# Message sums of the fourth layer: stored transposed one-hots, the edge weight folded into the one-hots, and one row tile in eight picked by TensorE

## The chip, the cores and the metric

The kernel runs on one core of one Trainium2 chip. The metric is the device time of one execution in microseconds, the median of several runs.

## The reference

A graph network of four layers on 3,125 nodes and 100,000 edges, sorted by destination, 128 features. The change lies in the fourth layer:

```python
src_f = x[src_idx]
dst_f = x[dst_idx]
ew = edge_weight[:, None]
msg_in = jnp.concatenate([src_f, dst_f, ew], axis=-1)
h = jax.nn.silu(msg_in @ mW1 + mb1)
messages = (h @ mW2 + mb2) * ew
aggregated = jax.ops.segment_sum(messages, dst_idx, num_segments=num_nodes)
```

The kernel multiplies by the two node blocks of mW1 once for each node, not for each edge, and by mW2 after the sum. For each edge there remain a gathered row of the source, a spread row of the destination, the edge weight's share, the silu, and the weighted sum by destination.

## The kernel before

Nodes lie in 25 windows of 125, edges in 800 tiles of 125, and four tiles make a quad. A team is a quad seen by one window of destinations; 200 quads give 224 teams. GpSimd gathers source rows from DRAM, one indirect DMA for each tile, into a ring of 20 quads; SyncE passes on a quad when its rows are in and frees its place when the last team of it has been added. For each team ScalarE widens stored bf16 one-hots to f32, TensorE transposes them (with the edge weight as a 126th row), ScalarE copies the transpose back, TensorE spreads the destinations' rows by it, VectorE adds the gathered rows, ScalarE applies silu, VectorE multiplies by the edge weight, TensorE sums by destination in f32, and VectorE adds to the accumulator. Teams overlap through double buffers. The attention layers before it already have every fourth quad's last tile picked by TensorE (a one-hot over all nodes, times the rows in SBUF, stored to DRAM and fetched into the ring).

Of the kernel before, what the change touches and what calls it, by code (L numbers as in the profile page):

```python
# [6 lines left out]
F32 = mybir.dt.float32  # L7
# [44 lines left out]
PICKS = QUADS // PICK  # L52
CUTS = ((0, 9), (9, 17), (17, WIN))
# [516 lines left out]
def pass_quads(sp, g, now, staged, rows_in, here, kept, step_done, held, fetch=None, fetched=(), fetching=None):  # L570
# [78 lines left out]
def attention(nc, g, table, xl, xr, ft, att, own_att, own_logit):  # L649
# [4 lines left out]
    with Scope(nc) as sc:  # L654
# [53 lines left out]
        @block.gpsimd  # L708
        def _(pool):
            gather_quads(pool, table, rows, now, held_up, staged, kept, rows_in, picks=True)  # L710

        @block.sync
        def _(sp):
# [5 lines left out]
            pass_quads(sp, g, now, staged, rows_in, here, kept, weighted, HELD, fetch, fetched, fetching)  # L719
# [420 lines left out]
def message_sums(nc, g, table, own):  # L1140
# [3 lines left out]
    width = D + 1  # L1144
    with Scope(nc) as sc:
# [10 lines left out]
        sums = sc.ps("sums", [P, 2, 512])  # L1156
        kept, here = sc.sem("kept"), sc.sem("here")
        names = ("held_up", "acc_clear", "made", "weighed", "turned", "copied", "spread", "added", "active", "tailed", "weighted", "summed", "accd")
        held_up, acc_clear, made, weighed, turned, copied, spread, added, active, tailed, weighted, summed, accd = (sc.sem(x) for x in names)
        rows_in = [sc.sem(f"rows_in{q}") for q in range(RING)]  # L1160
        staged = [sc.sem(f"staged{n}") for n in range(STAGES)]
        hot_in = [sc.sem(f"hot_in{q}") for q in range(AHEAD)]
        block = sc.block()

        @block.gpsimd
        def _(pool):
            gather_quads(pool, table, rows, now, held_up, staged, kept, rows_in)

        @block.sync
        def _(sp):  # L1170
            pass_quads(sp, g, now, staged, rows_in, here, kept, added, HALF)

        @block.scalar
        def _(act):
            begin(act, made, copied, active)
# [5 lines left out]
            def widen(k, m, q):  # L1181
                act.wait_ge(hot_in[q], landed(m))
                act.wait_ge(summed, after(k, AHEAD))
                act.copy(onehot[:, q, :, 0:P], hot[:, q, :].rearrange("p (j n) -> p j n", n=P)).then_inc(made, 1)

            def copy_turned(k, p):
                act.wait_ge(turned, after(k))
                act.wait_ge(spread, after(k, 2))
                act.activation(onehot_t[:, p, :], turn[:, p, 0:HALF * P], ACT.Identity).then_inc(copied, 1)

            def apply(k, p):
                act.wait_ge(added, after(k))
                act.wait_ge(weighted, after(k, 2))
                act.activation(hidden[:, p, :, :], z[:, p, :, :], ACT.Silu).then_inc(active, 1)

            for q in range(AHEAD):
                load_hot(q, q)
            for q in range(2):
                widen(q, 0, q)
            copy_turned(0, 0)  # L1200
            rounds = TEAMS // AHEAD
            with act.Fori(0, rounds - 1) as i:
                for q in range(AHEAD):
                    k = AHEAD * i + q
                    copy_turned(k + 1, 1 - q % 2)
                    widen(k + 2, i + (q + 2) // AHEAD, (q + 2) % AHEAD)
                    load_hot(k + AHEAD, q)
                    apply(k, q % 2)
            for q in range(AHEAD):
                k = TEAMS - AHEAD + q  # L1210
                copy_turned(k + 1, 1 - q % 2)
                widen(k + 2, rounds - 1, (q + 2) % AHEAD)
                apply(k, q % 2)

        @block.tensor
        def _(pe):
            begin(pe, turned, spread, summed)

            def turn_rows(k, q):
                pe.wait_ge(made, after(k))  # L1220
                pe.wait_ge(weighed, after(k))
                pe.wait_ge(copied, after(k, 2))
                for j in range(HALF):
                    ins = pe.transpose(turn[:, q % 2, j * P:(j + 1) * P], onehot[:, q, j, :], g.ident[0:P, 0:P])  # L1224
                ins.then_inc(turned, 1)

            def spread_rows(k, p):
                w = window_of(pe, g, k)
                pe.wait_ge(copied, after(k))
                pe.wait_ge(added, after(k, 2))  # L1230
                for j in range(HALF):
                    ins = pe.matmul(zp[:, p, j, :], onehot_t[:, p, j * P:(j + 1) * P],  # L1232
                                    own[:, bass.ds(w, 1), :].rearrange("p w f -> p (w f)"), start=True, stop=True)
                ins.then_inc(spread, 1)

            def sum_team(k, q):
                pe.wait_ge(tailed, after(k))
                pe.wait_ge(weighted, after(k))
# [5 lines left out]
            def team(k, q):  # L1244
                spread_rows(k, q % 2)
                turn_rows(k + 2, (q + 2) % AHEAD)
                if not (isinstance(k, int) and k == 0):
                    sum_team(k - 1, (q - 1) % AHEAD)

            turn_rows(0, 0)  # L1250
            turn_rows(1, 1)
            for q in range(AHEAD):
                team(q, q)
            with pe.Fori(1, TEAMS // AHEAD) as i:
                for q in range(AHEAD):
                    team(AHEAD * i + q, q)
# [3 lines left out]
        def _(dve):  # L1260
            begin(dve, weighed, added, tailed, weighted, accd)
            dve.memset(g.acc[:, :, :], 0.0).then_inc(acc_clear, 1)
            dve.wait_ge(acc_clear, 1)
# [12 lines left out]
            def add_team(k, p):  # L1276
                w = window_of(dve, g, k)
# [5 lines left out]
            def team(i, q, quad, slot):  # L1283
                k, p = AHEAD * i + q, q % 2
                first = isinstance(k, int)
                if not (first and k < 1):
                    weigh(k - 1, 1 - p)
# [4 lines left out]
                weigh_rows(k + 2, (q + 2) % AHEAD)  # L1292
                if not (first and k < 2):
                    add_team(k - 2, p)

            def teams(i):
                quads, slots = step_quads(nc, dve, g, AHEAD * i)
                for q in range(AHEAD):
                    team(i, q, quads[q], slots[q])

            weigh_rows(0, 0)
            weigh_rows(1, 1)
            teams(0)
            with dve.Fori(1, TEAMS // AHEAD) as i:
                teams(i)
            weigh(TEAMS - 1, 1)
            add_team(TEAMS - 2, 0)
            add_team(TEAMS - 1, 1)

# [579 lines left out]
def prepare(nc, g, sc, src, dst, edge_weight, x, nodes):  # L1889
# [26 lines left out]
    g.picked_src = nc.dram_tensor("picked_src", (PICKS + PER, P), F16, kind="Internal").ap()  # L1916
# [833 lines left out]
```

## Time and profile before

| what | value |
|---|---|
| time, median of 3 runs | 6442.91 us (6442.69 to 6443.1) |
| span of the profiled execution | 6442.7 us |
| gathers of the fourth layer, first to last start | 5142.6 to 6372.9 us |
| TensorE matmul busy over the span | 4709.2 us (73%) |
| VectorE busy | 3974.3 us (62%) |
| GpSimd busy | 3813.2 us (59%) |
| ScalarE busy | 1606.0 us (25%) |

The shares are means over stages with different limits. The stage that the change is about is the last fifth of the span; slices 33 to 40 of the page hold it, where 1 slice is 161 us:

```
PE   7868874888888748888887488888872666565565
DVE  8988126777777567777775777777757433333335
ACT  4764110111111111111111111111111144444443
POOL 0000002788777827887887278878770088888884
PEclk 9999995999999879999998799999985777777777
```

### The profile page before, as it was taken

To read this page: it belongs to the slowest core of one execution; us is meant where nothing else is said; L and a number is where in the kernel's file an instruction comes from. 1 tells how busy PE (TensorE), PEld (TensorE's weight loads), DVE (VectorE), ACT (ScalarE), POOL (GpSimd) and SP (SyncE) were. 2 spreads that over 40 slices of the span, in tenths; PEclk is the share of its full clock that TensorE was granted. 3 is DMA by queue.
4 is the path that set the end of the run, shared out by engine and by line. 5 is a ranking of instruction groups with operands and counts; after the bars stand their busy time and mean duration, and the time that the engine had idled before them with its cause. 6 is when DMAs were issued, how large, how long until landed. Compare 5 with 4: busy or idle time off the path is not lost. (4 is left out here: it accounts for less than half of the span.)

```text
span 6442.7 us, 137676 instructions
## 1 busy us (share of the span) xinstructions
PE 4709.2 (73%) x35731; PEld 4164.9 (65%) x35732; DVE 3974.3 (62%) x9254; ACT 1606.0 (25%) x3395; POOL 3813.2 (59%) x3122
## 2 busy tenths in 40 slices
PE   7868874888888748888887488888872666565565
PEld 5765333778888637788876377788762555555554
DVE  8988126777777567777775777777757433333335
ACT  4764110111111111111111111111111144444443
POOL 0000002788777827887887278878770088888884
PEclk9999995999999879999998799999985777777777
DMA  6863441333333323333333233333331122222221
GB/s 162 219 172 119 123 122 46 86 100 100 101 97 99 99 69 87 99 100 100 101 100 96 68 91 100 97 101 101 101 104 37 46 65 65 66 65 65 66 65 46
DMA packets 640443, 603.39 MB, mean 94 GB/s; under 512 B 245197, under 2 KB 579099, under 8 KB 639527
## 3 DMA queue, kind: packets, MB, share of 16 engines
q0 software_dynamic: 248480, 231.25, 16.0%
q10 hardware_dynamic: 234095, 211.99, 11.4%
q1 hardware_dynamic: 157719, 158.28, 9.3%
q8 instruction: 80, 1.31, 0.1%
q14 instruction: 69, 0.56, 0.0%
HBM read 498.50 MB, written 99.35 MB: 93 GB/s over the span
## 5 line engine op out<-in xcount | busy, mean ns | idle before, releaser
L566 POOL DMA_INDIRECT rows<-row_table,now x2250 | 2792.2, 1241 | 1601.6 <-issue 1511.9
L566 POOL DMA_INDIRECT rows<-node_table,now x800 | 987.9, 1235 | 566.4 <-issue 566.4
L867 PE MATMUL sums<-both,hot 125*125 125x137 f32 x5376 | 802.9, 295 | 169.9 <-DVE both L1013 127.2
L867 PEld LDWEIGHTS sums<-both,hot 125*125 125x125 f32 x5376 | 764.7, 199 | 251.0 <-issue 185.8
L998 DVE SCALAR_TENSOR_TENSOR z<-zp,own 125x512 f32<-125x512 f32 x672 | 463.8, 690 | 651.6 <-PE zp L856 646.0
L856 PE MATMUL zp<-rows,ident 125*125 x2700 | 780.9, 414 | 63.0 <-SPq L591 62.8
L853 PE MATMUL zp<-parts,hot_t 125*125 x8100 | 628.5, 228 | 230.1 <-issue 182.2
L875 PE MATMUL turn<-xr,ft 125*125 125x132 f32 x5700 | 744.5, 288 | 68.4 <-DVE ft L967 67.1
L740 ACT CAST hot<-hot 125x500 f32<-125x500 bf16 x672 | 408.7, 608 | 1466.1 <-PE sums L867 696.2
L875 PEld LDWEIGHTS turn<-xr,ft 125*125 125x125 f32 x5700 | 720.5, 200 | 73.5 <-DVE ft L967 69.7
L853 PEld LDWEIGHTS zp<-parts,hot_t 125*125 125x125 bf16 x8100 | 587.5, 140 | 268.2 <-issue 265.9
L967 DVE TENSOR_TENSOR ft<-turn,nodes 125x1000 f32<-125x1000 f32 (+1 forms) x450 | 559.4, 1244 | 98.3 <-ACT turn L750 50.0
L856 PEld LDWEIGHTS zp<-rows,ident 125*125 125x125 f32 x2700 | 471.1, 195 | 120.9 <-issue 68.6
L1291 DVE TENSOR_TENSOR z<-zp,rows 125x512 f32<-125x512 f32 x224 | 155.0, 692 | 622.7 <-SPq L591 505.3
L1224 PE MATMUL turn<-ident,onehot 125*126 125x125 f32 x904 | 178.8, 333 | 485.0 <-issue 469.2
L1013 DVE TENSOR_TENSOR both<-rows,xl 125x512 f32 (+1 forms) x672 | 461.0, 686 | 96.2 <-PE sums L867 90.2
L1224 PEld LDWEIGHTS turn<-ident,onehot 125*126 125x126 f32 x904 | 117.7, 168 | 529.2 <-issue 511.6
L1002 DVE TENSOR_REDUCE both<-z 125x16 f32<-125x512 f32 x672 | 456.9, 680 | 1.6
L1241 PE MATMUL sums<-values,onehot 125*125 125x129 f32 x1792 | 330.4, 346 | 0.0
L1232 PE MATMUL zp<-pb,onehot_t 126*125 x1792 | 321.2, 338 | 2.7 <-issue 0.2
L1516 DVE TENSOR_SCALAR hot<-nodes,both 125x522 bf16<-125x522 f16 x896 | 315.8, 418 | 5.9 <-PE bank L1555 5.6
L1555 PE MATMUL bank<-hot,hot_dst 125*125 125x261 bf16 x1792 | 261.4, 291 | 69.4 <-ACT counts L1592 29.3
(457 smaller groups left out, 6014.5 us busy)
## 6 DMA issues: line engine op xcount, KB each, us to landing
hot<-hots ACTq DMA_DIRECT2D x896, 122.1 KB
hot_t<-hots_t ACTq DMA_DIRECT2D x678, 122.1 KB
counts<-pairs SPq DMA_DIRECT2D x55, 685.1 KB
rows<-row_table,now POOLq DMA_INDIRECT x2250, 3.7
spread_slots<-slot_table POOLq DMA_DIRECT2D x56, 488.3 KB, 5.7
hots_t<-hot_t SPq DMA_DIRECT2D x112, 218.8 KB
hots<-hot_dst SPq DMA_DIRECT2D x112, 218.8 KB
pairs<-cells SPq DMA_DIRECT2D x25, 685.1 KB
```

The source lines that it names most:

```text
L566: pool.indirect_dma_start(rows[:, q, j, :], None, table, bass.IndirectOffsetOnAxis(ap=now[:, n, lane + j:lane + j + 1], axis=0)).then_inc( ...
L740: act.copy(hot32[:, q % 2, :], hot[:, q, :]).then_inc(made, 1)
L853: pe.matmul(zp[:, p, j, 0:ROW], hot_t[:, q, j * P:(j + 1) * P], own[part], start=part == 0 and j % 2 == 0, stop=False, skip_group_check=True)
L856: ins = pe.matmul(zp[:, p, 2 * half:2 * half + 2, 0:ROW], g.ident[0:P, 0:P], rows[:, bass.ds(at, 1), 2 * half:2 * half + 2, :].rearrange(" ...
L867: ins = pe.matmul(sums[:, p, 0:ACCW], hot32[:, p, j * P:(j + 1) * P], values[:, p, j, :], start=j == 0, stop=j == HALF - 1)
L875: ins = pe.matmul(bank, hot_n[:, w, :], xr[:, w, :], start=w == 0, stop=w == WIN - 1)
L967: dve.tensor_tensor(hot_n[:, lo:hi, :], src, each(nodes[:, lo:hi], P), ALU.is_equal).then_inc(noded, 1)
L998: dve.scalar_tensor_tensor(out=z[:, p, :, :], in0=zp[:, p, :, 0:D], scalar=0.0, in1=rows_of(own_att, HALF), op0=ALU.max, op1=ALU.mult).the ...
L1002: dve.tensor_reduce(bent[:, p, :, :], z[:, p, :, :].rearrange("p j (h c) -> p j h c", h=HEADS), AX_X, ALU.add).then_inc(reduced, 1)
L1013: dve.tensor_tensor(values[:, q % 2, :, 0:D].rearrange("p j (h c) -> p j h c", h=HEADS), rows[:, bass.ds(at, 1), :, 0:D].rearrange("p a j ...
L1232: ins = pe.matmul(zp[:, p, j, :], onehot_t[:, p, j * P:(j + 1) * P], own[:, bass.ds(w, 1), :].rearrange("p w f -> p (w f)"), start=True, s ...
L1241: ins = pe.matmul(sums[:, q % 2, 0:width], onehot[:, q, j, 0:P], values[:, q % 2, j, :], start=j == 0, stop=j == HALF - 1)
```

## The change

Every second quad leaves its last tile out of the gather, so GpSimd issues 700 indirect DMAs in the layer instead of 800. Those 100 tiles are picked by TensorE: VectorE compares the source numbers with the node numbers into a bf16 one-hot over 25 windows, TensorE runs 25 bf16 matmuls of 384 columns (three bf16 parts of the rows side by side), VectorE adds the three parts, ScalarE stores the rows to DRAM, and SyncE fetches them into the ring. The transposes of each team and the copies of them are gone: the stored transposed bf16 one-hots are loaded, with three rows of bf16 parts of the edge weight, and the spread is 12 bf16 matmuls (three parts of the destinations' rows) instead of 4 in f32. ScalarE widens the one-hots tile by tile with the edge weight as scale, in place of one copy for a team, and VectorE's multiplication by the edge weight and its two small copies are gone. At the layer's start VectorE cuts the two node tables into three bf16 parts. The first stage of the kernel stores the edge weight's parts and the source numbers; the other layers compute as before. The core of the diff:

```diff
+PICKED = tuple(range(PICK - 1, RING, PICK))
+EVERY = 2
+MORE = QUADS // EVERY
+OFTEN = tuple(range(EVERY - 1, RING, EVERY))
+SET = AHEAD
+SETS = MORE // SET
...
-def by_engine(q, picks):
-
-    return picks and q % PICK == PICK - 1
-
-
-def gather_quads(pool, table, rows, now, held_up, staged, kept, rows_in, picks=False):
+def gather_quads(pool, table, rows, now, held_up, staged, kept, rows_in, picks=()):
...
-            for j in range(HALF - 1 if by_engine(q, picks) else HALF):
+            for j in range(HALF - 1 if q in picks else HALF):
...
-            if fetch is not None and q % PICK == PICK - 3:
-                fetch(i, q + 2)
-            if by_engine(q, fetch is not None):
+            if q + lead in picks:
+                fetch(i, q + lead)
+            if q in picks:
                 hold(sp, rows_in[q], landed(i, HALF - 1), fetching)
-                sp.wait_ge(fetched[q // PICK], landed(i, len(PIECES)))
+                sp.wait_ge(fetched[picks.index(q)], landed(i, len(PIECES)))
...
+def message_sums(nc, g, table, at, pa, pb):
...
+    halves = ((0, 13), (13, WIN))
...
-        onehot = sc.sb("onehot", [P, AHEAD, HALF, P + 1])
-        onehot_t = sc.sb("onehot_t", [P + 1, 2, HALF * P])
-        z = sc.sb("z", [P, 2, HALF, D])
-        hidden = sc.sb("hidden", [P, 2, HALF, D])
-        values = sc.sb("values", [P, 2, HALF, width])
-        turn = sc.ps("turn", [P + 1, 2, 512])
+        hot_t = sc.sb("hot_t", [P + 3, AHEAD, HALF * P], BF16)
+        onehot = sc.sb("onehot", [P, AHEAD, HALF, P])
+        own_parts = sc.sb("own_parts", [P + 3, 3, WIN, D], BF16)
+        row_parts = sc.sb("row_parts", [P, WIN, 3, D], BF16)
+        left = at[:, N - FIVE * D:N].rearrange("p (w f) -> p w f", f=D)
+        nodes = sc.sb("nodes", [P, WIN])
+        srcs = sc.sb("srcs", [P, SET * P], F16)
+        hot_n = at.bitcast(BF16)[0:P, 0:WIN * P].rearrange("p (w e) -> p w e", e=P)
+        flat = pb[0:P, :, :].rearrange("p w f -> p (w f)")
+        places = (2 * HALF * D, 2 * HALF * width, 2 * D)
+        ends_at = [sum(places[:n + 1]) for n in range(len(places))]
+        z, values, picked = (flat[:, e - n:e] for n, e in zip(places, ends_at))
+        z = z.rearrange("p (a j f) -> p a j f", a=2, f=D)
+        values = values.rearrange("p (a j f) -> p a j f", a=2, f=width)
+        picked = picked.rearrange("p (a f) -> p a f", a=2)
         zp = sc.ps("zp", [P, 2, HALF, D])
         sums = sc.ps("sums", [P, 2, 512])
+        mixture = sc.ps("mixture", [P, 2, 512])
...
+            gather_quads(pool, table, rows, now, held_up, staged, kept, rows_in, OFTEN)
...
+            def fetch(i, q):
+                n = OFTEN.index(q)
+                sp.wait_ge(stored[n % 2], before(len(OFTEN) // 2 * i + n // 2 + 1, 16 * len(PIECES)))
+                wide(sp, rows[:, q, HALF - 1, :], g.more_rows[bass.ds(len(OFTEN) * i + n, 1), :, :].rearrange("a p f -> (a p) f"), fetched[n])
+
+            pass_quads(sp, g, now, staged, rows_in, here, kept, added, HALF, OFTEN, 1, fetch, fetched, fetching)
...
+            def load_spread(k, q, quad):
+                act.wait_ge(spread, after(k, AHEAD))
+                act.dma_start(hot_t[0:P, q, :], g.hots_t[bass.ds(k, 1), :, :].rearrange("a p n -> (a p) n")).then_inc(hot_t_in[q], 16)
+                act.dma_start(hot_t[P:P + 3, q, :], g.ew_rows[:, bass.ds(HALF * P * quad, HALF * P)]).then_inc(ew_in[q], 16)
...
-                act.copy(onehot[:, q, :, 0:P], hot[:, q, :].rearrange("p (j n) -> p j n", n=P)).then_inc(made, 1)
-
-            def copy_turned(k, p):
-                act.wait_ge(turned, after(k))
-                act.wait_ge(spread, after(k, 2))
-                act.activation(onehot_t[:, p, :], turn[:, p, 0:HALF * P], ACT.Identity).then_inc(copied, 1)
+                for j in range(HALF):
+                    ins = act.activation(onehot[:, q, j, :], hot[:, q, j * P:(j + 1) * P], ACT.Identity, scale=g.ew[:, bass.ds(HALF * k + j, 1)])
+                ins.then_inc(made, 1)
 
             def apply(k, p):
                 act.wait_ge(added, after(k))
-                act.wait_ge(weighted, after(k, 2))
-                act.activation(hidden[:, p, :, :], z[:, p, :, :], ACT.Silu).then_inc(active, 1)
-
+                act.wait_ge(summed, after(k, 2))
+                act.activation(values[:, p, :, 0:D], z[:, p, :, :], ACT.Silu).then_inc(active, 1)
...
+            def load_srcs(s):
+                act.dma_start(srcs[:, :], flat_srcs[bass.ds(SET * P * s, SET * P)].partition_broadcast(P)).then_inc(srcs_in, 16)
+
+            def lay(s):
+                act.wait_ge(srcs_in, landed(s))
+                if not (isinstance(s, int) and s == 0):
+                    act.wait_ge(noded, 2 * SET * s)
+                act.copy(spread_srcs[:, 0:SET * P], srcs[:, :]).then_inc(laid, 1)
...
+            def store_picked(t, p):
+                act.wait_ge(evicted, t + 1 + 2)
+                wide(act, g.more_rows[bass.ds(t, 1), :, :].rearrange("a p f -> (a p) f"), picked[:, p, :], stored[p])
...
+            def batch(b, storing=True, laying=True, loading=True, late=None, last=False):
+                for i in range(2):
+                    first = steps * b + AHEAD * i
+                    if not (last and i == 1):
+                        quads = four_quads(first + AHEAD - 1)
+                    for q in range(AHEAD):
+                        k, e = first + q, AHEAD * i + q
+                        apply(k, q % 2)
+                        if not (last and e >= steps - 3):
+                            load_spread(k + 3, (q + 3) % AHEAD, quads[q])
+                        if not (last and e >= steps - 2):
+                            widen(k + 2, 2 * b + i + (q + 2) // AHEAD, (q + 2) % AHEAD)
+                        if not (last and e >= steps - AHEAD):
+                            load_hot(k + AHEAD, q)
+                        if storing and e % 2:
+                            store_picked(SET * (b + 1) + e // 2 - 1, (e // 2 + 1) % 2)
+                        if late is not None and e == 1:
+                            store_picked(late, late % 2)
+                        if laying and e == steps - 2:
+                            lay(b + 2)
+                        if laying and loading and e == steps - 1:
+                            load_next(b + 3)
...
-            def turn_rows(k, q):
-                pe.wait_ge(made, after(k))
-                pe.wait_ge(weighed, after(k))
-                pe.wait_ge(copied, after(k, 2))
-                for j in range(HALF):
-                    ins = pe.transpose(turn[:, q % 2, j * P:(j + 1) * P], onehot[:, q, j, :], g.ident[0:P, 0:P])
-                ins.then_inc(turned, 1)
-
-            def spread_rows(k, p):
-                w = window_of(pe, g, k)
-                pe.wait_ge(copied, after(k))
+            begin(pe, spread, summed)
+            pe.sem_inc(mixed, 2)
+
+            def spread_rows(k, m, q, w):
+                p = q % 2
+                pe.wait_ge(hot_t_in[q], landed(m))
+                pe.wait_ge(ew_in[q], landed(m))
                 pe.wait_ge(added, after(k, 2))
                 for j in range(HALF):
-                    ins = pe.matmul(zp[:, p, j, :], onehot_t[:, p, j * P:(j + 1) * P],
-                                    own[:, bass.ds(w, 1), :].rearrange("p w f -> p (w f)"), start=True, stop=True)
+                    for part in range(3):
+                        ins = pe.matmul(zp[:, p, j, :], hot_t[:, q, j * P:(j + 1) * P], own_parts[:, part, bass.ds(w, 1), :].rearrange("p w f -> p (w f)"),
+                                        start=part == 0 and j == 0, stop=part == 2, skip_group_check=True)
                 ins.then_inc(spread, 1)
 
+            def pick(t, p, r):
+                lo, hi = halves[r]
+                pe.wait_ge(noded, 2 * t + r + 1)
+                if r == 0:
+                    pe.wait_ge(evicted, t + 1)
+                for w in range(lo, hi):
+                    ins = pe.matmul(mixture[:, p, 0:3 * D], hot_n[:, w, :], row_parts[:, w, :, :].rearrange("p k f -> p (k f)"), start=w == 0, stop=w == WIN - 1)
+                ins.then_inc(mixed, 1)
...
-                    ins = pe.matmul(sums[:, q % 2, 0:width], onehot[:, q, j, 0:P], values[:, q % 2, j, :], start=j == 0, stop=j == HALF - 1)
+                    ins = pe.matmul(sums[:, q % 2, 0:width], onehot[:, q, j, :], values[:, q % 2, j, :], start=j == 0, stop=j == HALF - 1)
...
+            def batch(b, first=False, picking=True, last=False):
+                for i in range(2):
+                    ws = windows_of(nc, pe, g, steps * b + AHEAD * i + 1)
+                    for q in range(AHEAD):
+                        k, e = steps * b + AHEAD * i + q, AHEAD * i + q
+                        if not (last and e == steps - 1):
+                            spread_rows(k + 1, 2 * b + i + (q + 1) // AHEAD, (q + 1) % AHEAD, ws[q])
+                        if picking:
+                            pick(SET * (b + 1) + e // 2, e // 2 % 2, e % 2)
+                        if not (first and e == 0):
+                            sum_team(k - 1, (q - 1) % AHEAD)
...
+            pe.wait_ge(rows_ready, 1)
+            for t in range(SET):
+                for r in range(2):
+                    pick(t, t % 2, r)
+            pe.wait_ge(own_ready, 1)
+            spread_rows(0, 0, 0, windows_of(nc, pe, g, 0, 2)[0])
...
+            for w in range(0, WIN, FIVE):
+                rest = pa[:, w:w + FIVE, :]
+                for k in range(3):
+                    link(dve.tensor_copy(row_parts[:, w:w + FIVE, k, :], rest))
+                    if k < 2:
+                        link(dve.tensor_tensor(left[0:P, :, :], rest, row_parts[:, w:w + FIVE, k, :], ALU.subtract))
+                    rest = left[0:P, :, :]
+            dve.sem_inc(rows_ready, 1)
...
+            def point(t, j, r):
+                lo, hi = halves[r]
+                dve.wait_ge(mixed, 2 * t + r + 1)
+                src = spread_srcs[:, j * P:(j + 1) * P].unsqueeze(1).broadcast_to([P, hi - lo, P])
+                dve.tensor_tensor(hot_n[:, lo:hi, :], src, each(nodes[:, lo:hi], P), ALU.is_equal).then_inc(noded, 1)
+
+            def evict(t, m, p):
+                dve.wait_ge(mixed, 2 * t + 4)
+                dve.wait_ge(stored[p], before(m, 16 * len(PIECES)))
+                dve.tensor_reduce(picked[:, p, :], mixture[:, p, 0:3 * D].rearrange("p (k f) -> p f k", k=3), AX_X, ALU.add).then_inc(evicted, 1)
+
+            dve.wait_ge(laid, 1)
+            for r in range(2):
+                point(0, 0, r)
+            for w in range(0, WIN, FIVE):
+                rest = pb[:, w:w + FIVE, :]
+                for k in range(3):
+                    link(dve.tensor_copy(own_parts[:, k, w:w + FIVE, :], rest))
+                    if k < 2:
+                        link(dve.tensor_tensor(left[:, :, :], rest, own_parts[:, k, w:w + FIVE, :], ALU.subtract))
+                    rest = left[:, :, :]
+            link(dve.memset(values[:, :, :, D:width], 1.0))
+            link(dve.memset(g.acc[:, :, :], 0.0))
+            dve.sem_inc(own_ready, 1)
+            for t in range(1, SET):
+                for r in range(2):
+                    point(t, t, r)
+                evict(t - 1, (t - 1) // 2, (t - 1) % 2)
+            dve.wait_ge(laid, 2)
+            point(SET, 0, 0)
...
-            def weigh_rows(k, q):
-                dve.wait_ge(summed, after(k, AHEAD))
-                dve.tensor_copy(onehot[:, q, :, P:P + 1], g.ew[:, bass.ds(HALF * k, HALF)].unsqueeze(2)).then_inc(weighed, 1)
-
-            def weigh(k, p):
-                s = bass.ds(HALF * k, HALF)
-                dve.wait_ge(summed, after(k, 2))
-                dve.wait_ge(active, after(k))
-                dve.tensor_tensor(values[:, p, :, 0:D], hidden[:, p, :, :], each(g.ew[:, s], D), ALU.mult).then_inc(weighted, 1)
-                dve.tensor_copy(values[:, p, :, D:width], g.ew[:, s].unsqueeze(2)).then_inc(tailed, 1)
...
+            def batch(b, first=False, pointing=True, more=True, evicting=True, late=None):
+                for i in range(2):
+                    k0 = steps * b + AHEAD * i
+                    quads, slots = step_quads(nc, dve, g, k0)
+                    if not (first and i == 0):
+                        ws = windows_of(nc, dve, g, k0 - 2)
+                    else:
+                        ws = (None, None, *windows_of(nc, dve, g, 0, 2))
+                    for q in range(AHEAD):
+                        k, e = k0 + q, AHEAD * i + q
+                        add_rows(k, q % 2, quads[q], slots[q])
+                        if pointing and e < steps - 1:
+                            point(SET * (b + 1) + (e + 1) // 2, (e + 1) // 2, (e + 1) % 2)
+                        elif pointing and more:
+                            dve.wait_ge(laid, b + 3)
+                            point(SET * (b + 2), 0, 0)
+                        if evicting and e % 2 == 0:
+                            t = e // 2 - 1
+                            evict(SET * (b + 1) + t, 2 * (b + 1) + t // 2, t % 2)
+                        if late is not None and e == 0:
+                            evict(late, late // 2, late % 2)
+                        if not (first and e < 2):
+                            add_team(k - 2, q % 2, ws[q])
...
+    g.more_src = nc.dram_tensor("more_src", (MORE, P), F16, kind="Internal").ap()
+    g.more_rows = nc.dram_tensor("more_rows", (MORE, P, D), F32, kind="Internal").ap()
+    g.ew_rows = nc.dram_tensor("ew_rows", (3, E), BF16, kind="Internal").ap()
...
+                sp.dma_start(g.more_src, src16[:, 1, :]).then_inc(kept, 16)
                 sp.wait_ge(tiled, 1)
                 sp.dma_start(g.tile_src, tile_src[:, :]).then_inc(kept, 16)
-                sp.wait_ge(kept, 16 * 3)
+                sp.wait_ge(ew_cut, 3)
+                for k in range(3):
+                    sp.dma_start(g.ew_rows[k, :].rearrange("(r l) -> r l", l=rlen), ew_parts[k][:, :]).then_inc(kept, 16)
+                sp.wait_ge(kept, 16 * 7)
...
+             + [(pb[P + k:P + k + 1, :, :], n3("mW1")[2 * D:2 * D + 1, :].unsqueeze(1).broadcast_to([1, WIN, D])) for k in range(3)]
...
-        message_sums(nc, g, table, pb)
+        message_sums(nc, g, table, at, pa, pb)
```

## Rows read from the trace of the kernel before

**Rows 1.** Windows by time: attention at 2600 us, then the fourth layer at 5900 us.

```profile
core 0: us, PE busy (x) PEld busy (x) DVE busy (x) ACT busy (x) POOL busy (x), PEclk, DMA share, GB/s
2600.00:2800.00 200.00, 172.46 (x1496) 161.26 (x1494) 147.00 (x309) 34.50 (x96) 160.66 (x130) 0.98 0.40 102
...
5900.00:6100.00 200.00, 122.54 (x739) 113.58 (x737) 69.70 (x183) 89.43 (x130) 160.36 (x131) 0.79 0.27 66
```

**Rows 2.** Groups of instructions, 5440 to 6443 us, the fourth layer (172 teams).

```profile
L566 POOL DMA_INDIRECT rows<-node_table,now x607 | 750.2, 1236 | 185.0 <-issue 185.0
L1241 PE MATMUL sums<-values,onehot 125*125 125x129 f32 x1384 | 250.4, 341 | 0.0
...
L1291 DVE TENSOR_TENSOR z<-zp,rows 125x512 f32<-125x512 f32 x172 | 119.0, 692 | 470.8 <-SPq L591 380.4 <-PE zp L1232 89.6
```

**Rows 3.** Groups of instructions, 2400 to 3000 us, an attention layer.

```profile
L867 PE MATMUL sums<-both,hot 125*125 125x137 f32 x784 | 114.5, 290 | 27.1 <-DVE both L1013 25.2 <-DVE acc L1021 1.9
...
L967 DVE TENSOR_TENSOR ft<-turn,nodes 125x1000 f32<-125x1000 f32 (+1 forms) x87 | 108.3, 1244 | 15.0 <-ACT turn L750 8.0 <-issue 5.6 <-PE turn L875 0.7
L853 PE MATMUL zp<-parts,hot_t 125*125 x1368 | 104.4, 226 | 31.1 <-issue 27.4 <-DVE both L1005 3.1 <-DMA hot_t<-hots_t 0.5
```

More of the change, by code:

```diff
@@ L564, in gather_quads, with pass_quads @@
             hold(pool, kept, RING * i + q + 1, held_up)
-            for j in range(HALF - 1 if by_engine(q, picks) else HALF):
+            for j in range(HALF - 1 if q in picks else HALF):
                 pool.indirect_dma_start(rows[:, q, j, :], None, table,
                                         bass.IndirectOffsetOnAxis(ap=now[:, n, lane + j:lane + j + 1], axis=0)).then_inc(rows_in[q], 16)
-def pass_quads(sp, g, now, staged, rows_in, here, kept, step_done, held, fetch=None, fetched=(), fetching=None):
+def pass_quads(sp, g, now, staged, rows_in, here, kept, step_done, held, picks, lead, fetch, fetched, fetching):
     def stage(n, group):
@@ L709, in _ @@
         def _(pool):
-            gather_quads(pool, table, rows, now, held_up, staged, kept, rows_in, picks=True)
+            gather_quads(pool, table, rows, now, held_up, staged, kept, rows_in, PICKED)
         @block.sync
@@ L717, in fetch @@
                 wide(sp, rows[:, q, HALF - 1, :], store[bass.ds(t, 1), :, :].rearrange("a p f -> (a p) f"), fetched[q // PICK])
-            pass_quads(sp, g, now, staged, rows_in, here, kept, weighted, HELD, fetch, fetched, fetching)
+            pass_quads(sp, g, now, staged, rows_in, here, kept, weighted, HELD, PICKED, 2, fetch, fetched, fetching)
             sp.wait_ge(mixed, len(CUTS) * (PICKS + 1))
@@ L1137, in _ @@
                 add_team(TEAMS - 2 + q, q + 2, ws[q])
-def message_sums(nc, g, table, own):
+def message_sums(nc, g, table, at, pa, pb):
     width = D + 1
+    halves = ((0, 13), (13, WIN))
+    steps = 2 * AHEAD
+    assert MORE == SET * SETS and SETS < TEAMS // steps - 2 and len(OFTEN) % 2 == 0 and 3 * D <= 512 and SET * P <= 512 and N <= 2 * (N - FIVE * D)
     with Scope(nc) as sc:
@@ L1155, in message_sums @@
+        z = z.rearrange("p (a j f) -> p a j f", a=2, f=D)
+        values = values.rearrange("p (a j f) -> p a j f", a=2, f=width)
+        picked = picked.rearrange("p (a f) -> p a f", a=2)
         zp = sc.ps("zp", [P, 2, HALF, D])
         sums = sc.ps("sums", [P, 2, 512])
+        mixture = sc.ps("mixture", [P, 2, 512])
+        spread_srcs = sc.ps("spread_srcs", [P, 512])
         kept, here = sc.sem("kept"), sc.sem("here")
-        names = ("held_up", "acc_clear", "made", "weighed", "turned", "copied", "spread", "added", "active", "tailed", "weighted", "summed", "accd")
@@ L1159, in message_sums @@
-        held_up, acc_clear, made, weighed, turned, copied, spread, added, active, tailed, weighted, summed, accd = (sc.sem(x) for x in names)
+        names = ("held_up", "step", "own_ready", "rows_ready", "made", "spread", "added", "active", "summed", "accd")
+        held_up, step, own_ready, rows_ready, made, spread, added, active, summed, accd = (sc.sem(x) for x in names)
+        srcs_in, laid, noded, mixed, evicted, fetching = (sc.sem(x) for x in ("srcs_in", "laid", "noded", "mixed", "evicted", "fetching"))
@@ L1160, in message_sums @@
+        stored = sc.sems("stored")
+        fetched = [sc.sem(f"fetched{n}") for n in range(len(OFTEN))]
         rows_in = [sc.sem(f"rows_in{q}") for q in range(RING)]
         staged = [sc.sem(f"staged{n}") for n in range(STAGES)]
-        hot_in = [sc.sem(f"hot_in{q}") for q in range(AHEAD)]
+        hot_in, hot_t_in, ew_in = ([sc.sem(f"{x}{q}") for q in range(AHEAD)] for x in ("hot_in", "hot_t_in", "ew_in"))
         block = sc.block()
+        batches = TEAMS // steps
         @block.gpsimd
@@ new lines, in lay, with load_next @@
+            def lay(s):
[3 more added lines that the diff above has]
+                act.copy(spread_srcs[:, 0:SET * P], srcs[:, :]).then_inc(laid, 1)
+            def load_next(s):
+                act.wait_ge(laid, s)
+                load_srcs(s)
+            def store_picked(t, p):
+                act.wait_ge(evicted, t + 1 + 2)
+                wide(act, g.more_rows[bass.ds(t, 1), :, :].rearrange("a p f -> (a p) f"), picked[:, p, :], stored[p])
@@ new lines, in four_quads @@
+            def four_quads(k):
+                return step_quads(nc, act, g, k)[0]
+            def batch(b, storing=True, laying=True, loading=True, late=None, last=False):
[20 more added lines that the diff above has]
+                            load_next(b + 3)
@@ L1196, in _ @@
+            load_srcs(0)
             for q in range(AHEAD):
                 load_hot(q, q)
+            quads = four_quads(0)
+            for q in range(3):
+                load_spread(q, q, quads[q])
+            lay(0)
+            load_next(1)
             for q in range(2):
                 widen(q, 0, q)
[L1200 to L1213, printed above, removed]
+            lay(1)
+            load_next(2)
+            for t in range(SET - 1):
+                store_picked(t, t % 2)
+            with act.Fori(0, SETS - 3) as b:
+                batch(b)
+            batch(SETS - 3, loading=False)
+            batch(SETS - 2, laying=False)
+            batch(SETS - 1, storing=False, laying=False, late=MORE - 1)
@@ L1215, in _ @@
+            with act.Fori(SETS, batches - 1) as b:
+                batch(b, storing=False, laying=False)
+            batch(batches - 1, storing=False, laying=False, last=True)
         @block.tensor
         def _(pe):
-            begin(pe, turned, spread, summed)
-            def turn_rows(k, q):
-                pe.wait_ge(made, after(k))
-                pe.wait_ge(weighed, after(k))
-                pe.wait_ge(copied, after(k, 2))
-                for j in range(HALF):
-                    ins = pe.transpose(turn[:, q % 2, j * P:(j + 1) * P], onehot[:, q, j, :], g.ident[0:P, 0:P])
-                ins.then_inc(turned, 1)
@@ L1238, in sum_team @@
-                pe.wait_ge(weighted, after(k))
+                pe.wait_ge(made, after(k))
+                pe.wait_ge(active, after(k))
                 pe.wait_ge(accd, after(k, 2))
                 for j in range(HALF):
-                    ins = pe.matmul(sums[:, q % 2, 0:width], onehot[:, q, j, 0:P], values[:, q % 2, j, :], start=j == 0, stop=j == HALF - 1)
+                    ins = pe.matmul(sums[:, q % 2, 0:width], onehot[:, q, j, :], values[:, q % 2, j, :], start=j == 0, stop=j == HALF - 1)
@@ L1242, in sum_team @@
                 ins.then_inc(summed, 1)
[L1244 to L1256, printed above, removed]
+            def batch(b, first=False, picking=True, last=False):
[9 more added lines that the diff above has]
+                            sum_team(k - 1, (q - 1) % AHEAD)
@@ new lines, in _ @@
+            pe.wait_ge(rows_ready, 1)
[4 more added lines that the diff above has]
+            spread_rows(0, 0, 0, windows_of(nc, pe, g, 0, 2)[0])
+            batch(0, first=True)
+            with pe.Fori(1, SETS - 1) as b:
+                batch(b)
+            with pe.Fori(SETS - 1, batches - 1) as b:
+                batch(b, picking=False)
+            batch(batches - 1, picking=False, last=True)
@@ L1276, in add_team @@
-            def add_team(k, p):
-                w = window_of(dve, g, k)
+            begin(dve, added, accd)
+            dve.sem_inc(evicted, 2)
+            link = Link(dve, step)
+            link(dve.tensor_scalar(nodes[:, :], g.iota[0:P, 0:WIN], float(P), g.lane[:, :], ALU.mult, ALU.add))
+            link(dve.tensor_scalar(nodes[:, :], nodes[:, :], float(-(N // 2)), None, ALU.add))
+            for w in range(0, WIN, FIVE):
[5 more added lines that the diff above has]
+                    rest = left[0:P, :, :]
@@ L1278, in add_team @@
+            link(dve.memset(g.acc[:, :, :], 0.0))
[6 more added lines that the diff above has]
+            point(SET, 0, 0)
+            def add_team(k, p, w):
                 dve.wait_ge(summed, after(k))
@@ L1281, in add_team, with add_rows @@
                 dve.tensor_tensor(row, row, sums[:, p:p + 1, 0:width], ALU.add).then_inc(accd, 1)
[L1283 to L1287, printed above, removed]
+            def add_rows(k, p, quad, slot):
                 dve.wait_ge(here, (quad & 255) + 1)
@@ L1291, in team @@
                 dve.tensor_tensor(z[:, p, :, :], zp[:, p, :, :], rows[:, bass.ds(slot, 1), :, :].rearrange("p a j f -> p (a j) f"), ALU.add).then_inc(added, 1)
[L1292 to L1308, printed above, removed]
+            def batch(b, first=False, pointing=True, more=True, evicting=True, late=None):
[21 more added lines that the diff above has]
+                            add_team(k - 2, q % 2, ws[q])
@@ L1311, in take_sums @@
+            batch(0, first=True)
+            with dve.Fori(1, SETS - 2) as b:
+                batch(b)
+            batch(SETS - 2, more=False)
+            batch(SETS - 1, pointing=False, evicting=False, late=MORE - 1)
+            with dve.Fori(SETS, batches) as b:
+                batch(b, pointing=False, evicting=False)
+            for k in range(TEAMS - 2, TEAMS):
+                add_team(k, k % 2, window_of(dve, g, k))
 def take_sums(dve, bank, chunks, plus, out, taken=None):
@@ L2578, in layer3 @@
         pa = sc.sb("pa", [P, WIN, D])
-        pb = sc.sb("pb", [P + 1, WIN, D])
+        pb = sc.sb("pb", [128, WIN, D])
         own = sc.sb("own", [P, WIN, D])
@@ L2593, in layer3 @@
                   (u1[:, :, :], n3("uW1").rearrange("(b i) o -> i b o", b=2)), (m2[:, :], n3("mW2")), (u2[:, :], n3("uW2")),
-                  (pb[P:P + 1, :, :], n3("mW1")[2 * D:2 * D + 1, :].unsqueeze(1).broadcast_to([1, WIN, D]))]
+                  ]
+             + [(pb[P + k:P + k + 1, :, :], n3("mW1")[2 * D:2 * D + 1, :].unsqueeze(1).broadcast_to([1, WIN, D])) for k in range(3)]
              + [(row[:, n, :], n3(v).partition_broadcast(P)) for n, v in enumerate(("mb1", "ub1", "ub2"))]
@@ L2717, in program @@
         layer0(nc, g, a, x, table, pairs)
-        prepare_runs(nc, g, sc)
-        if upto >= 2:
-            layer1(nc, g, a, x, rows)
+        g.acc = sc.sb("acc", [P, WIN, ACCW])
+        with Scope(nc) as runs:
+            prepare_runs(nc, g, runs)
+            if upto >= 2:
+                layer1(nc, g, a, x, rows)
         if upto >= 3:
```

11 lines of the change are left out of this document (3 added, 8 removed).

## Prediction

> In the fourth layer GpSimd sets the pace. It issues 131 gathers in 200 us [rows 1], each 1.24 us with 0.30 us before the next, 1.54 us in all, and waits for nothing but issue; VectorE's add waits mostly for SyncE, which waits for rows [rows 2]. Eight hundred gathers make 1233 us, 5.5 us for each of 224 teams. The change removes 100: 154 us. GpSimd keeps 1.54 us a gather beside the attention's picks too [rows 1], so I expect the same here, 1079 us, or 4.82 us a team.
>
> The others must keep that pace. TensorE drops the transposes. A team's f32 sum costs 1.46 us at granted clock 0.79 [rows 1, 2] and 1.17 us at 0.98; twelve bf16 spread matmuls take 0.92 us; half a pick, 12.5 matmuls of 384 columns, is at most 2.8 us by columns from the 132-column spread, 0.076 us each [rows 3]. I take 2.2. That is 4.3 us, at most 4.9, at a high clock, which a TensorE 86% busy had in attention [rows 1]. VectorE: 0.69 for the add [rows 2], about 1.9 for half a one-hot, scaled from 1.24 us for 1000 elements [rows 3], about 0.8 for the rest: 3.4 us. Both have slack. Cutting tables and the first pick delay the first team by some 60 us, which the ring covers and the last 24 teams, without picks, give back. I add 11 us for a late end and the extra stores in the first stage: 6443 - 154 + 11 = 6300 us.
>
> The strongest way to the other side: TensorE keeps clock 0.79 and, waiting in order for one-hots and sums, needs 5.8 us a team for 200 teams, 60 us at the start and 3 us for each of the last teams: 1292 us against 1233, or 6502 us in all.
>
> Range 6276 to 6375 us; faster 0.93, same 0.02, slower 0.05.

## The result, and the profile after

The changed kernel takes 6279.09 us (median of 4 runs, 6270.66 to 6287.83), before 6442.8 us: ratio 0.9748, 95% interval 0.9737 to 0.976, or 164 us less. Its profiled execution spans 6277.8 us. From its page, the busy digits of 40 slices (157 us each) and the gather's group; from slice 34 on TensorE's digit is mostly 8 and its clock's 9, where before they were 5 or 6 and 7:

```profile
PE   7878884788888756888888568888886348888875
...
PEclk9998996899999978999998779999998679999996
...
L567 POOL DMA_INDIRECT rows<-node_table,now x700 | 848.9, 1213 | 536.0 <-issue 531.7
```

The same group of the kernel before, over the whole span:

```profile
L566 POOL DMA_INDIRECT rows<-node_table,now x800 | 987.9, 1235 | 566.4 <-issue 566.4
```

The mean gather fell from 1235 to 1213 ns. One tile's view (the node table) gives shortest, median and longest duration and the first and last start, first before, then after:

```profile
L566 POOL DMA_INDIRECT rows<-node_table,now x800: 1205/1209/1711, 5142.6 to 6372.9; - x160
```

```profile
L567 POOL DMA_INDIRECT rows<-node_table,now x700: 1205/1209/1834, 5147.9 to 6208.8; - x175
```

Three stretches make up the whole difference of 164.9 us between the two spans. From first to last gather there were 1230.3 us and are 1060.9 (169.4 less); the first gather starts 5.3 us later; from the last gather to the end there were 69.8 us and are 69.0. GpSimd went from 1.540 to 1.518 us a gather (first to last start, over 799 and 699 steps): 100 gathers at 1.540 us are 154.0 us, and 0.022 us on each of the other 700 is 15.4 us.

Windows of the kernel after (columns as in the rows of before):

```profile
5180.00:5200.00 20.00, 6.92 (x24) 5.11 (x25) 15.59 (x18) 0.00 (x0) 16.04 (x14) 0.52 0.17 42
...
5220.00:5240.00 20.00, 20.00 (x185) 18.28 (x184) 15.56 (x20) 11.23 (x30) 15.91 (x14) 1.00 0.49 135
...
5400.00:5600.00 200.00, 171.12 (x1376) 149.66 (x1377) 119.72 (x151) 89.04 (x224) 159.78 (x133) 0.97 0.44 114
...
6100.00:6200.00 100.00, 57.33 (x405) 52.58 (x405) 18.43 (x42) 38.20 (x101) 79.89 (x67) 0.71 0.39 101
```

The last column but two is the granted clock. Until 5213 us, when the first team's add starts, VectorE cuts tables and makes the first one-hots, while GpSimd fills the ring. Then TensorE is 100% busy and catches up; from 5400 us on it is 86% busy at a granted clock of 0.97, against 61% at 0.79 [rows 1], and GpSimd issues 133 gathers in 200 us, against 131. After the last pick, at 6060 us, it falls back to 0.71. The groups of the catch-up, 5220 to 5300 us, first the picks, then VectorE's add, once a team:

```profile
L1313 PE MATMUL mixture<-row_parts,at 125*125 125x384 bf16 x275 | 48.3, 326 | 0.0
...
L1321 PE MATMUL sums<-pb,onehot 125*125 125x129 f32 x178 | 23.5, 273 | 0.0
...
L1303 PE MATMUL zp<-own_parts,hot_t 128*125 x273 | 19.5, 221 | 0.0
...
L1407 DVE TENSOR_TENSOR pb<-zp,rows 125x512 f32<-125x512 f32 x22 | 15.1, 686 | 11.6 <-issue 10.0 <-SPq L592 1.6
```

Twenty-two teams in 80 us, 3.6 us each: the others can go faster than GpSimd's 4.7 us a team (1060.9 / 224). In the steady part (5440 us to the end) VectorE's add waits for rows again, as before [rows 2]:

```profile
L1407 DVE TENSOR_TENSOR pb<-zp,rows 125x512 f32<-125x512 f32 x164 | 113.3, 691 | 374.0 <-SPq L592 360.9 <-issue 6.4 <-PE zp L1303 6.4
```

### The profile page after: what moved, and what is told of

Its sections match the earlier page's. It is cut to its first block and busy times, and to the rows that moved or that the text cites. A ratio compares the mean times of both kernels' runs of the same rounds, so it can differ in the third digit from the quotient of the medians.

```text
span 6277.8 us, 144041 instructions
## 1 busy us (share of the span) xinstructions
PE 4840.2 (77%) x38223; PEld 4248.4 (68%) x38224; DVE 4168.5 (66%) x8933; ACT 1523.6 (24%) x3777; POOL 3673.5 (59%) x3022
## 5 line engine op out<-in xcount | busy, mean ns | idle before, releaser
L567 POOL DMA_INDIRECT rows<-row_table,now x2250 | 2791.5, 1241 | 1606.3 <-issue 1511.5
L567 POOL DMA_INDIRECT rows<-node_table,now x700 | 848.9, 1213 | 536.0 <-issue 531.7
L1313 PE MATMUL mixture<-row_parts,at 125*125 125x384 bf16 x2500 | 471.2, 342 | 79.9 <-DVE at L1370 79.1
L1313 PEld LDWEIGHTS mixture<-row_parts,at 125*125 125x125 bf16 x2500 | 341.8, 143 | 156.7 <-issue 49.7
L1407 DVE TENSOR_TENSOR pb<-zp,rows 125x512 f32<-125x512 f32 x224 | 154.5, 690 | 421.7 <-SPq L592 386.3
L1370 DVE TENSOR_TENSOR at<-spread_srcs,nodes 125x1625 bf16<-125x1625 f32 x200 | 355.8, 1780 | 19.0 <-PE mixture L1313 13.6
L1688 PE MATMUL bank<-hot,hot_dst 125*125 125x261 bf16 x1792 | 262.9, 291 | 69.8 <-DVE hot L1649 36.4
L1303 PE MATMUL zp<-own_parts,hot_t 128*125 x2688 | 219.1, 233 | 119.8 <-DVE pb L1407 112.3
```

What stands on the lines that cost most here:

```text
L567: pool.indirect_dma_start(rows[:, q, j, :], None, table, bass.IndirectOffsetOnAxis(ap=now[:, n, lane + j:lane + j + 1], axis=0)).then_inc( ...
L1313: ins = pe.matmul(mixture[:, p, 0:3 * D], hot_n[:, w, :], row_parts[:, w, :, :].rearrange("p k f -> p (k f)"), start=w == 0, stop=w == WIN ...
L1370: dve.tensor_tensor(hot_n[:, lo:hi, :], src, each(nodes[:, lo:hi], P), ALU.is_equal).then_inc(noded, 1)
```

## Why gathers got shorter: what the two traces say

I took each gather of the fourth layer and looked which VectorE instruction was running when it started. Before, 99 of 800 started inside the messages' multiply by the edge weight (L1273, both operands in SBUF); 87 of these lasted over 1225 ns, and no other gather did. Their surplus over 1209 ns is 21.0 us. A stretch of the timeline before (start, duration):

```profile
5500.62 1.21 POOL L566 DMA_INDIRECT rows<-node_table,now  x1 [0.30 <-issue]
...
5502.04 0.69 DVE L1273 TENSOR_TENSOR values<-hidden,ew 125x512 f32<-125x512 f32 x1 [1.60 <-PE sums L1241]
5502.14 1.67 POOL L566 DMA_INDIRECT rows<-node_table,now  x1 [0.30 <-issue]
...
5502.65 0.17 DVE L1274 COPY values<-ew 125x4 f32 x1
5502.81 0.69 DVE L1291 TENSOR_TENSOR z<-zp,rows 125x512 f32<-125x512 f32 x1
```

The multiply ran from 5502.04 to 5502.73 us, and the gather that started inside it, at 5502.14, took 0.46 us longer than its neighbour. After, the gathers of the steady part start outside VectorE's work or inside instructions with one operand in PSUM, and keep their 1.21 us:

```profile
5499.86 0.69 DVE L1407 TENSOR_TENSOR pb<-zp,rows 125x512 f32<-125x512 f32 x1 [1.60 <-SPq L592]
5500.47 1.71 DVE L1370 TENSOR_TENSOR at<-spread_srcs,nodes 125x1500 bf16<-125x1500 f32 x1
5500.52 1.21 POOL L567 DMA_INDIRECT rows<-node_table,now  x1 [0.30 <-issue]
```

Nine of the 700 gathers after are stretched too, by 3.0 us in all, all of them between 5150 and 5186 us, while VectorE cuts the tables: four started inside subtractions with two SBUF operands, five inside the casts that write the destinations' parts (L1383, one SBUF operand, 0.49 us each). None of 8 that started inside the casts for the sources' parts (L1360, strided writes, 0.82 us each) is stretched.

Theory: GpSimd sets the pace with 0.305 us plus the gather's duration, and a gather that starts inside a VectorE instruction with two SBUF operands waits for its end. The casts show that two operands in SBUF aren't the only way to stretch a gather; no run takes the casts apart. Rivals: the cheaper work of each team is itself worth part of the 164 us; transposes, ScalarE or DMA load stretched the gathers; the late start costs time.

## Experiments

### The spread change alone

```diff
-            gather_quads(pool, table, rows, now, held_up, staged, kept, rows_in, OFTEN)
+            gather_quads(pool, table, rows, now, held_up, staged, kept, rows_in)
...
-            for t in range(SET):
-                for r in range(2):
-                    pick(t, t % 2, r)
```

> The new spread, the weight folded into the one-hots, all 800 tiles gathered, no picks. Theory (the pace is the number of gathers, each 0.305 us plus its duration, and a gather that starts while VectorE multiplies two operands from SBUF lasts longer): the multiply is gone, so 800 gathers take 1213 us instead of 1230 and the kernel about 6426 us, 17 us less than before. Rival (the cheaper work of each team is itself worth a good part of the 164 us): well under 6400 us. Second rival (the extra 10 us of the gain came with the smaller number of gathers): 6443 us.

The picks, their one-hots and the cutting of the source table are left out with them. 6435.45 us against 6455.75 us of before on that chip, ratio 0.9965 (0.9951 to 0.998): 20 us less. The mean gather is 1213 ns, as in the changed kernel. From first to last gather there are 1212.7 us, as the theory had it. Dropping the transposes and three VectorE instructions of each team brings no more than the shorter gathers: the kernel is far from the rival's 6400 us.

### The kernel before without the multiply

```diff
-                act.activation(hidden[:, p, :, :], z[:, p, :, :], ACT.Silu).then_inc(active, 1)
+                act.activation(values[:, p, :, 0:D], z[:, p, :, :], ACT.Silu).then_inc(active, 1)
...
-                dve.tensor_tensor(values[:, p, :, 0:D], hidden[:, p, :, :], each(g.ew[:, s], D), ALU.mult).then_inc(weighted, 1)
```

> The kernel before, with the messages' multiplication by the edge weight left out: ScalarE's silu writes what TensorE sums (the output isn't the reference's). Theory (the multiply stretched 87 gathers by 21 us in all): about 6422 us, and a mean gather of 1.21 us. Rival (the transposes, ScalarE or the DMA load stretched them): 6443 us, and a mean gather of 1.235 us.

6435.57 us, ratio 0.9961 (0.9946 to 0.9975): also 20 us less. The kernel leaves out the weighting of the messages; the column of weights beside them is now written by a maximum of the weights with themselves (125x4) in place of the small copy. Transposes, ScalarE's copies and the DMA load are all there, and yet the gathers are short:

```profile
L566 POOL DMA_INDIRECT rows<-node_table,now x800 | 969.1, 1211 | 568.1 <-issue 568.1
```

The longest gather took 1222 ns, where before it was 1711. The multiply was the cause. (The small maximum has two SBUF operands too, but lasts 0.13 us: none of the 30 gathers that started inside it was stretched.)

### The multiply put back into the changed kernel, twice

```diff
+            def again(k, p):
+                dve.wait_ge(active, after(k))
+                dve.wait_ge(again_done, after(k, 1))
+                dve.tensor_tensor(spare[:, :, :], values[:, p, :, 0:D], each(g.ew[:, bass.ds(HALF * k, HALF)], D), ALU.mult).then_inc(again_done, 1)
```

> The changed kernel with one more VectorE multiply for each team, values by edge weights, both from SBUF, into a spare tile that nobody reads. VectorE has room for it. Theory (such a multiply stretches gathers): 12 to 20 us more than the changed kernel, 6291 to 6299 us, mean gather 1.23 us or more. Rival (no stretch): 6279 us, mean gather 1.213 us.

> The changed kernel with the multiply of two SBUF operands again, now beside the changed kernel on the same chip. In its first trace 101 gathers were stretched by 30 us in all, so 15 to 30 us more than the changed kernel; rival (no stretch): no difference.

First run: 6309.51 us, ratio to before 0.9766 (0.9749 to 0.9782), above the expected 6291 to 6299; the changed kernel wasn't run on that chip, so the difference has no partner there. Second, beside the changed kernel (6270.5 us): 6292.87 us, 22 us more. Mean gather 1257 and 1251 ns; in the second trace 112 gathers started inside the multiply, 94 were stretched, by 27.5 us in all.

```profile
L567 POOL DMA_INDIRECT rows<-node_table,now x700 | 875.6, 1251 | 532.8 <-issue 531.3
...
5243.62 0.68 DVE L1409 TENSOR_TENSOR pb<-pb,ew 125x512 f32<-125x512 f32 x1
5243.71 1.67 POOL L567 DMA_INDIRECT rows<-node_table,now  x1 [0.30 <-issue]
```

### The same amount of VectorE work, with one operand in PSUM

```diff
+                dve.tensor_tensor(spare, zp[:, p, :, :], rows[:, bass.ds(slot, 1), :, :].rearrange("p a j f -> p (a j) f"), ALU.mult).then_inc(again_done, 1)
                 dve.tensor_tensor(z[:, p, :, :], zp[:, p, :, :], rows[:, bass.ds(slot, 1), :, :].rearrange("p a j f -> p (a j) f"), ALU.add).then_inc(added, 1)
```

> The changed kernel with one more VectorE multiply of the same size for each team, but of the spread rows in PSUM by the gathered rows in SBUF. Theory (only an instruction that reads both operands from SBUF stretches gathers): mean gather 1.21 us and the time of the changed kernel within 5 us. Rival (any further VectorE work of 0.69 us a team stretches gathers or costs time): 18 us more, as with the multiply of two SBUF operands.

> The changed kernel once more, beside the three runs that are built on it: 0.975 of the kernel before.

6265.13 us, beside 6265.61 us of the changed kernel (ratio to before 0.9751, 0.9734 to 0.9767) on the same chip. Of its gathers 89 started inside the added multiply (0.69 us each, as the other one), and none was stretched:

```profile
L567 POOL DMA_INDIRECT rows<-node_table,now x700 | 848.0, 1211 | 534.3 <-issue 525.7
```

It isn't the amount of work on VectorE that counts here, but where its operands lie.

### The picks alone

```diff
-                    for part in range(3):
-                        ins = pe.matmul(zp[:, p, j, :], hot_t[:, q, j * P:(j + 1) * P], own_parts[:, part, bass.ds(w, 1), :].rearrange("p w f -> p (w f)"),
-                                        start=part == 0 and j == 0, stop=part == 2, skip_group_check=True)
+                    ins = pe.matmul(zp[:, p, j, :], onehot_t[:, p, j * P:(j + 1) * P],
+                                    pb[0:P + 1, bass.ds(w, 1), :].rearrange("p w f -> p (w f)"), start=True, stop=True)
...
+                    ins = pe.transpose(turn[:, q % 2, j * P:(j + 1) * P], onehot[:, q, j, :], g.ident[0:P, 0:P])
...
-        mixture = sc.ps("mixture", [P, 2, 512])
+        mixture = sc.ps("mixture", [P, 1, 512])
```

> The picks alone: 700 gathers, but transposes, f32 spread and VectorE's multiply as before; one bank for the picked rows instead of two. Theory (only the number of gathers counts, while the others keep pace): 700 gathers at 1.538 us, about 6443 - 154 + 5 = 6294 us. Rival (TensorE with transposes, f32 spread and picks, some 4.9 us a team at the full clock and more at a lower one, falls behind): 6325 us or more, at clock 0.8 over 6443 us.

6363.97 us, ratio 0.9853 (0.9833 to 0.9873): 92 us less than before, not 149, and over the 6325 us from which on the rival counted. The gathers run from 5148.4 to 6233.9 us, 1.553 us each, but 126.7 us pass from the last one to the end of the span (6360.6 us), against 69. TensorE, VectorE and ScalarE were behind and had to finish. The granted clock was at 1.00, so they were not behind for want of clock. Windows of it:

```profile
5400.00:5600.00 200.00, 171.99 (x1282) 154.79 (x1283) 143.17 (x254) 86.35 (x132) 160.32 (x131) 1.00 0.34 83
...
6200.00:6300.00 100.00, 68.26 (x547) 62.55 (x546) 48.85 (x140) 46.93 (x77) 28.47 (x22) 0.98 0.21 51
```

Its waits, 5500 to 5900 us (engine, line, releaser, us, times, longest):

```profile
DVE flat L1417 <- PE zp L1305: 97.1, 64, 2.2
...
PE mixture L1315 <- DVE flat L1393: 59.4, 40, 1.8
```

Here VectorE's add waits for TensorE and no longer for rows, and TensorE waits for the single bank's reader. With both parts' tiles there was no PSUM for a second bank, so I tried the single bank by itself.

### One bank in the changed kernel

```diff
-        mixture = sc.ps("mixture", [P, 2, 512])
+        mixture = sc.ps("mixture", [P, 1, 512])
...
-                    pe.wait_ge(evicted, t + 1)
+                    pe.wait_ge(evicted, t + 2)
```

> The changed kernel with one bank for the picked rows instead of two, as the picks alone had it. If the single bank was what made the picks alone 60 us dearer than 700 gathers are: well over the changed kernel, 30 us or more. If it was TensorE's further work (transposes, f32 spread) on top: within 5 us of the changed kernel, 0.975 of before, since TensorE has slack enough here to wait for the bank.

> The changed kernel, beside the two before it: 0.975 of the kernel before.

The add of the three parts also moves ahead of the next one-hot on VectorE, as in the run before. 6269.06 us, beside 6270.5 us of the changed kernel (0.9739, 0.9723 to 0.9755). The single bank costs nothing where TensorE has slack. How the loss of the picks alone divides between the further work and the wait for the bank, which only hurts together with it, isn't settled.

### More start-up work

```diff
-            for w in range(0, WIN, FIVE):
+            for w in 2 * tuple(range(0, WIN, FIVE)):
                 rest = pa[:, w:w + FIVE, :]
```

> The changed kernel with the source table cut into its three parts twice over, about 16 us more on VectorE before the first team. Theory (the ring of 20 quads covers the start, and TensorE catches up later): no change, within 4 us. Rival (the late start is on the path): 16 us more.

6264.02 us against 6265.61 us. The second cutting takes 20.6 us, more than the 16 expected, and the first team's add starts 87 us after the first gather in place of 66. The start isn't on the path.

### Seven quads in ten

```diff
-OFTEN = tuple(range(EVERY - 1, RING, EVERY))
-SET = AHEAD
+OFTEN = tuple(q for q in range(RING) if 7 * (q + 1) // 10 > 7 * q // 10)
+SET = 5
...
+    parts_of = ((0,), (1,), (2,), (3, 4), (5,), (6,), (7,), (8, 9))
```

> Picks for seven quads in ten instead of one in two: 140 picks and 660 gathers, five picks for eight teams. Theory (gathers set the pace as long as TensorE keeps up; in the catch-up after the start it needed 3.6 us a team with half a pick, about 4.1 us with five eighths against 4.47 us of gathers): 40 gathers less at 1.516 us, 55 to 61 us under the changed kernel. Rival (TensorE and the late start set the end now): no more than 30 us under it.

6201.37 us, ratio 0.9648 (0.9631 to 0.9664), 64 us under the changed kernel beside it (55 to 61 were expected), and the fastest of all. Gathers from 5138.3 to 6137.9 us, 1.517 us each. A window of it:

```profile
5500.00:5700.00 200.00, 196.69 (x1686) 177.73 (x1685) 154.70 (x185) 94.40 (x249) 159.73 (x133) 1.00 0.47 127
```

TensorE is 98% busy and GpSimd still issues 133 gathers in 200 us: the two are about balanced.

## Why the prediction was right, and where it was off

The forecast was 6300 us, in a range of 6276 to 6375, and faster with a chance of 0.93. Measured were 6279 us, only 3 us above the lower end. The main cause is the one it named: GpSimd issues one indirect gather after another and sets the pace of the fourth layer, and 100 of 800 gathers are gone, 154.0 us at 1.540 us each. The 21 us below the forecast are 15 us of shorter gathers, which it did not foresee, and some 6 us of an allowance of 11 that were not needed.

- **GpSimd sets the pace, before and after.** Right. With the lighter spread alone (stored transposed one-hots, weight folded in) and all 800 tiles gathered, the kernel was only 20 us faster. With 660 gathers in place of 700 the changed kernel was a further 64 us faster.
- **A gather keeps costing 1.54 us.** This was the step that was off. It took 1.518 us, and over 700 gathers that is 15 us. The change also took away VectorE's multiply by the edge weight, whose two operands both lay in SBUF, and gathers that started inside it waited for its end: 87 of 99 such gathers, 21.0 us in all. With the multiply alone left out of the kernel before, it was 20 us faster; put back into the changed kernel, it cost 22 us; a multiply of the same size with one operand in PSUM cost nothing (6265.1 us against 6265.6). The Trainium skill says in "SBUF — State Buffer", section "SBUF: two separate sides", that VectorE and GpSimd have a port pair in common, an exclusive lock, which the one that starts first holds to its end, and that a VectorE instruction with two SBUF inputs takes it only against a GpSimd operation that reads SBUF. The gather reads its row numbers from a tile in SBUF. These runs agree as far as the multiply goes, and not for the gather: in the kernel before, 183 of 184 multiplies that began while a gather ran took their usual 0.69 us. The forecast had the mean of 1236 ns in its rows and did not look at the spread behind it: the median is 1209.
- **TensorE keeps up at a high clock.** Right in kind, and too cautious in size: 4.3 to 4.9 us a team were reckoned, and the catch-up at full clock took 3.6. Half a pick, the 12.5 matmuls that fall to a team, was taken as 2.2 us and measured 2.2 (48.3 us for 275 matmuls, times 12.5). The sum over separate groups counted time twice that overlaps on the engine: in 80 us of catch-up the three groups add up to 91.3 us. The granted clock rose from 0.79 to 0.97 with the added work.
- **Eleven us for a late end and more stores at the start.** Not needed as such. From last gather to end there were 69.0 us, before 69.8; the first gather started 5.3 us later in this pair of traces, and in two other profiles of the changed kernel, on other chips, at 5135 and 5138 us, so I put that down to no cause. The first team's add came 62 us later than before (60 forecast), and a second cutting of the source table, 21 us more of start-up work, changed nothing (6264.0 us against 6265.6).
- **The other side, TensorE at a low clock falling behind.** The low clock did not come: it was 0.97, not 0.79. Falling behind was near all the same, at the full clock. With the picks alone, transposes, f32 spread and multiply kept (and one PSUM bank for the picks), the granted clock was 1.00, and the kernel was 92 us faster and not the 149 expected, because the last gather was followed by 127 us of work instead of 69. Apart, the two halves bring 92 and 20 us, together 164: by itself the lighter spread bought no more than the shorter gathers, and beside the picks it took work off TensorE. The single bank cost the changed kernel nothing (6269.1 us against 6270.5); how much it cost where TensorE was behind, no run shows.

## What to carry to other kernels

Where one engine issues without pause and everybody waits for it, count its instructions and look at the spread of their durations, not only the mean: a mean above the median can name a second cost. Moving work to an engine with slack pays until that engine is full; the time of a catch-up, when it runs at 100%, tells how far to go (here to seven picks in ten quads, 6201 us). Keep VectorE instructions with two SBUF operands away from GpSimd's gathers, or give them an operand in PSUM: a multiply of the same size cost 22 us in one form and nothing in the other.

## What the runs showed of the hardware that I had not expected

In the trace before, a stretched gather lasted as if it had begun at the multiply's end less about 0.13 us: its surplus over 1209 ns was what was left of the multiply when it started, less 0.12 to 0.13 us (ns: 542 ns left, 411 surplus; 371 and 243; 209 and 82). Gathers that started in the last 0.13 us lost nothing, nor did those already running when a multiply began. Where a gather started within about 0.04 us after the multiply, it was the multiply that grew, from 0.693 us to 0.73 to 0.77 us, and the gather kept its 1.21 us. A multiply that began while a gather had been running for more than 0.014 us kept its 0.69 us.

A VectorE instruction with one SBUF operand can stretch a gather too. In the trace after, 10 gathers started inside the casts of 0.49 us that write the destinations' bf16 parts: five with 407 to 412 ns left were stretched by 275 to 283 ns, again what was left less 0.13 us, and five in the last 10 ns were not. None of 8 inside the casts of 0.82 us with strided writes was stretched.

The attention layers show the multiply's effect too, in the trace before: 2250 gathers with a mean of 1241 ns, 244 of which started inside the weighing of the gathered rows (L1013, rows and weights both in SBUF), 193 of them stretched, by 51.1 us in all. I have not tried to move the weights there to PSUM, so what it would bring isn't shown.
